# Storing the last output tile as two 64-partition transfers from two engines in an eight-core attention and expert kernel

## The chip, the cores and the metric

The kernel runs on the eight cores of one Trainium2 chip. Every core runs the same program on its own four of the 32 batch entries. The metric is the device time of the slowest core in microseconds, as the median of several runs.

## What is computed

Two layers of cross-attention with a feed-forward part behind each. A core has 4 x 64 = 256 rows of width 128 (its part of `x`).

```
x = x + xattn0(layernorm(x), ctx)      # 16 heads of 64, 64 queries and 64 keys for each batch entry
x = x + ffn0(layernorm(x))             # ternary weights 128 -> 512 -> 128, gelu
x = x + xattn1(layernorm(x), ctx)
x = x + experts(layernorm(x))          # 8 experts 128 -> 128, the best 2 mixed by their gates
return x
```

All of it is in float32. The last line's sum is what the kernel stores: `out` has the shape 2 x 128 x 128 on each core, 64 KB for each of two tiles.

## The kernel before

A core works on two tiles of 128 rows, `t` = 0 and 1, with rows on partitions. The work on TensorE is written out by hand in one order, kept in two tables (in which order products start and finish), and each product's result goes to one of eight PSUM banks. VectorE, ScalarE and GpSimd run hand-written lists of their own and wait on semaphores. None of this is touched by the change.

What matters here is how the program ends. The gated expert outputs of both tiles are summed in PSUM on TensorE, and the bias products (`add_biases(1)`, then `add_biases(0)`, L443) close the two sums, tile 1 first. Then:

- VectorE runs `add_halves(1)` (L959): it adds the sum of tile 1 in PSUM and a partial sum in SBUF, writes `y_out[:, 1, :]` and raises `y_ready[1]`. It is VectorE's last instruction.
- ScalarE runs `result_out(act, 0)` (L601): it copies the sum of tile 0 from PSUM to `y_out[:, 0, :]` and raises `y_ready[0]`. It is ScalarE's last instruction.
- SyncE, which has issued all loads but one by then (L242 to L255) and has only the stores left, waits for `y_ready[0]`, issues the store of tile 0 (L259), waits for `y_ready[1]`, issues the store of tile 1 (L259 again), and waits until `y_stored` has reached 32. Each store raises it by 16 in all when it has landed.
- L44 is a line of the language's own code: the jump at the end of each engine's list, with a drain of that engine and the closing barrier of all engines.

The one load that SyncE does not issue is that of `x` (L649), the first instruction of ScalarE. It is ScalarE's only transfer.

Of the kernel before, what the change touches and what calls it, by code (L numbers as in the profile page):

```python
# [7 lines left out]
def xattn_ffn_two_layers(nc, x, ctx_keys, wq, wk, wv, wo, w1, w2, we, small, out):  # L8
# [11 lines left out]
    P, T, D = x.shape  # L20
# [23 lines left out]
    with es:  # L44
        def sb(name, shape, dt=fp32):
            return es.enter_context(nc.sbuf_tensor(name, shape, dt))

        def sem(name):
            return es.enter_context(nc.semaphore(name))

        def per_tile(name):
            return [sem(f"{name}{t}") for t in range(T)]
# [59 lines left out]
        y_out = sb("y_out", [P, T, D])  # L112
# [23 lines left out]
        acc_step, y_ready, y_stored = per_tile("acc_step"), per_tile("y_ready"), sem("y_stored")  # L136
# [69 lines left out]
        def filled(engine, *name):  # L206

            if FINISH[name] >= filled_known.get(engine, 0):
                filled_known[engine] = FINISH[name] + 1
                engine.wait_ge(bank_filled, FINISH[name] + 1)  # L210
            return bank[bank_no(*name)]
# [26 lines left out]
        @block.sync  # L238
        def _(sp):

            half = slice(0, INNER // 2), slice(INNER // 2, INNER)
            sp.dma_start(ctx_keys_sb[:, :], ctx_keys).then_inc(ld_ctx_keys, 16)  # L242
            sp.dma_start(wq_sb[0][:, half[0]], wq[0][0]).then_inc(ld_q0[0], 16)
            sp.dma_start(wk_late[:, :], wk[0]).then_inc(ld_k0_late, 16)
            sp.dma_start(wq_sb[0][:, half[1]], wq[0][1]).then_inc(ld_q0[1], 16)
            sp.dma_start(w1_in[:, :], w1).then_inc(ld_w1, 16)
            sp.dma_start(w2_in[:, :, :], w2).then_inc(ld_w2, 16)
            sp.dma_start(wv_sb[0][:, :], wv[0]).then_inc(ld_v[0], 16)
            sp.dma_start(small_sb[:, :], small).then_inc(ld_small, 16)
            sp.dma_start(wk_next[:, :], wk[1]).then_inc(ld_k1, 16)  # L250
            sp.dma_start(wo_sb[0][:, :, :], wo[0]).then_inc(ld_o[0], 16)
            sp.dma_start(wv_sb[1][:, :], wv[1]).then_inc(ld_v[1], 16)
            sp.dma_start(wq_sb[1][:, :], wq[1]).then_inc(ld_q1, 16)
            sp.dma_start(wo_sb[1][:, :, :], wo[1]).then_inc(ld_o[1], 16)
            sp.dma_start(we_sb[:, :, :], we).then_inc(ld_e, 16)  # L255

            for t in range(T):
                sp.wait_ge(y_ready[t], 1)
                sp.dma_start(out[t], y_out[:, t, :]).then_inc(y_stored, 16)  # L259
            sp.wait_ge(y_stored, 16 * T)  # L260

        @block.tensor
        def _(pe):
# [330 lines left out]
        def gates_out(engine, t):  # L594
            src = filled(engine, "gT", t)
            move_out(engine, gateT[:, t, :], src[0:E, 0:P], "gT", t)

        def result_out(engine, t):
            rest = filled(engine, "sum", t)
            if engine is nc.scalar:  # L600
                engine.activation(y_out[:, t, :], rest[:, 0:D], ACT.Copy).then_inc(y_ready[t], 1)  # L601
            else:
                engine.tensor_copy(y_out[:, t, :], rest[:, 0:D]).then_inc(y_ready[t], 1)
# [13 lines left out]
        def _(act):  # L617
# [105 lines left out]
            gated(1, 7)  # L723
            gates_out(act, 1)
            result_out(act, 0)

        @block.gpsimd
        def _(pool):
# [388 lines left out]
```

## Time and profile before

| | |
|---|---|
| time before, median of 3 runs | 68.36 us (68.24 to 68.58) |
| time of the profiled execution | 68.28 us |
| its span, slowest core (core 2) | 66.5 us |
| spans of the eight cores | 65.2 to 66.5 us |
| granted TensorE clock, every core | 1.000 |
| TensorE busy | 62.3 us, 94% of the span |
| transfers | 5.22 MB read, 0.13 MB written |

The span goes from the first to the last instruction of a core; the time is 1.78 us longer than the span of the slowest core, for what lies before and behind it. A row of the profile gives the engine (PE is TensorE, DVE VectorE, ACT ScalarE, SP SyncE; a `q` behind the name is the engine's own instruction queue, which issues transfers), the line of the kernel, the operation and what it writes and reads. Times are microseconds from the start of the span.

### The profile page before, as it was taken

How to read it: one execution, taken by the hardware profiler on the slowest of the kernel's cores; microseconds unless marked ns; L12 is line 12 of the kernel's file. 1: busy time of each engine (PE TensorE's matmuls, PEld its weight loads, DVE VectorE, ACT ScalarE, POOL GpSimd, SP SyncE). 2: the span in 40 equal slices, each digit the busy share in tenths (PEclk: the TensorE clock that was granted, in tenths of full speed). 3: DMA queues.
4: the chain of work that ended last, by engine and by line, in shares of the span. 5: the costliest groups of instructions: out<-in, count | busy, mean ns of one | idle time of the engine just before them, and what ended most of it. 6: DMA issues, size and time to landing. Idle time of an engine off the chain costs nothing.

```text
span 66.5 us, 2029 instructions; the slowest of 8 cores (65.2 to 66.5 us)
## 1 busy us (share of the span) xinstructions
PE 62.3 (94%) x823; PEld 48.5 (73%) x823; DVE 44.5 (67%) x139; ACT 35.3 (53%) x84; POOL 18.1 (27%) x42
## 2 busy tenths in 40 slices
PE   4999899999999999899999999999999999999930
PEld 1337598989564898787698988785589797586920
DVE  0017702997999699999653388987989658584610
ACT  3500250772768693658436768985771461697110
POOL 5117300006074252801425050066056030300000
PEclk9999999999999999999999999999999999999999
DMA  0698998999997100000000000000000000000002
GB/s 0 162 268 253 328 268 228 245 251 219 254 357 281 47 0 0 15 0 0 0 0 0 0 0 10 5 0 0 0 10 0 0 10 0 0 0 0 0 0 79
DMA packets 2296, 5.47 MB, mean 82 GB/s; under 512 B 272, under 2 KB 656, under 8 KB 2288
## 3 DMA queue, kind: packets, MB, share of 16 engines
q1 hardware_dynamic: 2144, 5.22, 28.5%
q8 instruction: 6, 0.10, 0.6%
q10 hardware_dynamic: 144, 0.13, 0.6%
q14 instruction: 2, 0.02, 0.1%
HBM read 5.22 MB, written 0.13 MB: 80 GB/s over the span
## 4 chain that ended last, share of the span: by engine, by line
PE 87%; DVE 6%; issue 2%; ACT 1%; POOL 0%; POOLq 0%
PE bank L323 11%; PE bank L298 11%; PE bank L309 11%; PE bank L374 9%; PE bank L274 7%; PE bank L337 7%; PE bank L418 5%; PE bank L361 5%; PE bank L347 4%; PE bank L434 4%; PE bank L383 3%; PE bank L392 3%; DVE tern_gt L874 2%; PE bank L315 2%; DVE oT L557 1%
## 5 line engine op out<-in xcount | busy, mean ns | idle before, releaser
L613 POOL TENSOR_TENSOR probs<-probs,row_inv 128x512 f32<-128x512 f32 x8 | 8.5, 1058 | 20.8 <-DVE row_inv L847 20.8
L323 PEld LDWEIGHTS bank<-xnT,wq_sb 128*128 128x128 f32 x64 | 7.9, 192 | 1.2 <-issue 1.0
L828 DVE TENSOR_REDUCE row_max<-bank 128x4 f32<-128x256 f32 x16 | 6.0, 417 | 4.0 <-PE bank L337 4.0
L323 PE MATMUL bank<-xnT,wq_sb 128*128 128x128 f32 x64 | 8.3, 278 | 0.3 <-ACT xnT L555 0.3
L374 PE MATMUL bank<-wo_sb,oT 128*128 128x128 f32 x64 | 8.4, 280 | 0.2 <-DVE oT L557 0.2
L731 POOL TENSOR_TENSOR ln_rs<-ln_ve,neg_half 128x1 f32<-128x1 f32 x8 | 4.8, 597 | 12.0 <-DVE ln_ve L804 12.0
L374 PEld LDWEIGHTS bank<-wo_sb,oT 128*128 128x128 f32 x64 | 7.6, 192 | 0.5 <-DVE oT L557 0.3
L622 ACT ACTIVATE probs<-probs 128x512 f32<-128x512 f32 x8 | 5.0, 627 | 3.1 <-DVE probs L834 3.1
L361 PEld LDWEIGHTS bank<-pT,v 64*64 64x64 f32 x256 | 4.5, 134 | 2.2 <-issue 1.9
L555 ACT ACTIVATE xnT<-bank 128x128 f32<-128x128 f32 x6 | 1.7, 277 | 8.1 <-PE bank L315 8.0
L555 ACT ACTIVATE pT<-bank 128x512 f32<-128x512 f32 x7 | 4.1, 598 | 3.5 <-PE bank L347 3.4
L834 DVE TENSOR_TENSOR probs<-bank,row_max 128x256 f32<-128x256 f32 x16 | 5.8, 403 | 0.0
L274 PE MATMUL bank<-one 128*128 128x512 bf16 x11 | 4.9, 632 | 0.9 <-POOL one L755 0.9
L841 DVE TENSOR_REDUCE row_sum<-probs 128x8 f32<-128x512 f32 x8 | 5.4, 680 | 0.3
L361 PE MATMUL bank<-pT,v 64*64 64x64 f32 x256 | 5.3, 223 | 0.1
L337 PEld LDWEIGHTS bank<-kT,qT 64*64 64x64 f32 x256 | 4.3, 134 | 1.4 <-issue 0.8
L555 ACT ACTIVATE qT<-bank 128x512 f32<-128x512 f32 x7 | 4.1, 592 | 1.9 <-PE bank L323 1.9
L337 PE MATMUL bank<-kT,qT 64*64 64x64 f32 x256 | 5.1, 223 | 0.0
L798 DVE BATCH_NORM_STATS2 ln_st<-x_res 128x6 f32<-128x128 f32 x8 | 2.3, 293 | 4.0 <-DMA x_res<-in_x 3.8
L555 ACT ACTIVATE oT<-bank 128x256 f32<-128x256 f32 x12 | 4.0, 380 | 1.5 <-PE bank L361 1.3
L347 PE MATMUL bank<-ident,probs 128*128 128x128 f32 x32 | 4.8, 277 | 0.0
L555 ACT ACTIVATE kT<-bank 128x512 f32<-128x512 f32 x6 | 3.5, 596 | 2.1 <-PE bank L298 2.1
(97 smaller groups left out, 111.6 us busy)
## 6 DMA issues: line engine op xcount, KB each, us to landing
wo_sb<-in_L_xattn_Wo SPq DMA_DIRECT2D x2, 512.0 KB, 13.9
wv_sb<-in_L_xattn_Wv SPq DMA_DIRECT2D x2, 384.0 KB, 11.2
wq_sb<-in_L_xattn_Wq SPq DMA_DIRECT2D x2, 256.0 KB, 5.8
w_in<-in_L_ffn_W SPq DMA_DIRECT2D x2, 256.0 KB, 6.3
wq_sb<-in_L_xattn_Wq SPq DMA_DIRECT2D x1, 512.0 KB, 14.0
we_sb<-in_L_ffn_We SPq DMA_DIRECT2D x1, 512.0 KB, 16.1
wk_next<-in_L_xattn_Wk SPq DMA_DIRECT2D x1, 384.0 KB, 10.7
ctx_keys_sb<-in_ctx_keys SPq DMA_DIRECT2D x1, 288.0 KB, 3.9
```

Of the source, the lines that this page charges most:

```text
L274: pe.matmul(dst[:, :], one16[:, :].to_broadcast([P, P]), one16[:, :].to_broadcast([P, BANK]), start=True, stop=True)
L298: last = pe.matmul(dst[:, n * TOKENS:(n + 1) * TOKENS], w, cT[:, :], start=True, stop=True)
L309: finish(pe.matmul(dst[:, :].rearrange("k (j d) -> k j d", j=HP), keys_of, w[:, p, :, :], start=True, stop=True), "v", l, t, p)
L323: last = pe.matmul(dst[:, n * P:(n + 1) * P], wq_sb[l][:, j * P:(j + 1) * P], xnT[2 * l][:, t, :], start=True, stop=True)
L337: last = pe.matmul(dst[a][b * NQ:(b + 1) * NQ, n * NK:(n + 1) * NK], qT[t][p * DH:(p + 1) * DH, j, b * NQ:(b + 1) * NQ], kT[l][p * DH:(p + ...
L347: last = pe.transpose(dst[:, n * P:(n + 1) * P], probs[t][:, i * HALF + n, :, :], ident[:, :])
L361: last = pe.matmul(dst[b][p * DH:(p + 1) * DH, n * NQ:(n + 1) * NQ], v[l][a * NK:(a + 1) * NK, t, p, j, :], pT[t][a * NK:(a + 1) * NK, j, ...
L374: last = pe.matmul(dst[:, 0:D], oT[t][:, j, :], wo_sb[l][:, j, :], start=(j == 0), stop=(j == HP - 1))
L555: engine.activation(dst, src, ACT.Copy).then_inc(free(*name), 1)
L613: engine.tensor_tensor(e, e, r.unsqueeze(2).to_broadcast([P, 2 * HALF, NK]), ALU.mult).then_inc(probs_ready[i][t], 1)
L828: dve.tensor_reduce(row_max[:, l, t, i, a, :], src[a], axis=AX.X, op=ALU.max).then_inc(max_ready[i][t], 1)
L834: dve.tensor_tensor(probs[t][:, i * HALF:(i + 1) * HALF, a, :], src[a], row_max[:, l, t, i, a, :].unsqueeze(2).to_broadcast([P, HALF, NK]) ...
```

## The change

The loop over the two stores is written out. SyncE still stores tile 0 whole, and then only partitions 0 to 63 of tile 1. ScalarE gets the other half: after its last activation it waits for `y_ready[1]` and issues the store of partitions 64 to 127. SyncE's closing wait counts three transfers.

```diff
-            for t in range(T):
-                sp.wait_ge(y_ready[t], 1)
-                sp.dma_start(out[t], y_out[:, t, :]).then_inc(y_stored, 16)
-            sp.wait_ge(y_stored, 16 * T)
+            sp.wait_ge(y_ready[0], 1)
+            sp.dma_start(out[0], y_out[:, 0, :]).then_inc(y_stored, 16)
+            sp.wait_ge(y_ready[1], 1)
+            sp.dma_start(out[1][0:P // 2], y_out[0:P // 2, 1, :]).then_inc(y_stored, 16)
+            sp.wait_ge(y_stored, 16 * (T + 1))
...
             gated(1, 7)
             gates_out(act, 1)
             result_out(act, 0)
+            act.wait_ge(y_ready[1], 1)
+            act.dma_start(out[1][P // 2:], y_out[P // 2:, 1, :]).then_inc(y_stored, 16)
```

The end of SyncE's list, as a difference (a minus is before, a plus is the changed kernel; sizes are partitions x elements, and the brackets name the semaphores waited on):

```order
 L254 DMA wo_sb<-in_L_xattn_Wo 128x1024
 L255 DMA we_sb<-in_L_ffn_We 128x1024
-L259 DMA out<-y_out 128x128 [waits y_ready0]
-L259 DMA out<-y_out 128x128 [waits y_ready1]
+L258 DMA out<-y_out 128x128 [waits y_ready0]
+L260 DMA out<-y_out 64x128 [waits y_ready1]
 L44 UNCONDITIONAL_BRANCH [waits y_stored]
```

SyncE keeps two stores in the same places behind the same waits; the second has 64 partitions in place of 128.

The end of ScalarE's list before:

```order
L646 ACTIVATE acc<-bank,gate_rs 128x128 [waits gate_ready0]
L646 ACTIVATE acc<-bank,gate_rs 128x128 [waits gate_ready1]
L555 ACTIVATE gateT<-bank 8x128 [waits bank_filled]
L601 ACTIVATE y_out<-bank 128x128 [waits bank_filled]
L44 UNCONDITIONAL_BRANCH
```

And in the changed kernel, where every line number behind the first edit is higher by one:

```order
L647 ACTIVATE acc<-bank,gate_rs 128x128 [waits gate_ready0]
L647 ACTIVATE acc<-bank,gate_rs 128x128 [waits gate_ready1]
L556 ACTIVATE gateT<-bank 8x128 [waits bank_filled]
L602 ACTIVATE y_out<-bank 128x128 [waits bank_filled]
L728 DMA out<-y_out 64x128 [waits y_ready1]
L44 UNCONDITIONAL_BRANCH
```

ScalarE gets one more instruction, a store behind its last activation; nothing else in its list has moved.

## Rows read from the trace of the kernel before

**Rows 1.** Spans and granted clock of the cores.
```profile
core 2: 66.5 us, clock 1.000
core 3: 65.2 us, clock 1.000
```

**Rows 2.** The page: the chain that ended last, shares by engine.
```profile
PE 87%; DVE 6%; issue 2%; ACT 1%; POOL 0%; POOLq 0%
```

**Rows 3.** Timeline from 63.0 us: start, us, engine, line, instruction, idle before it.
```profile
63.04 0.71 PE L443 MATMUL bank<-small_sb,gateT 8*128 8x128 f32 x4
63.63 0.29 DVE L959 TENSOR_TENSOR y_out<-bank,acc 128x128 f32<-128x128 f32 x1 [0.95 <-PE bank L443]
63.78 0.28 ACT L601 ACTIVATE y_out<-bank 128x128 f32<-128x128 f32 x1 [1.71 <-PE bank L443]
64.08 0.82 SPq L259 DMA_DIRECT2D out<-y_out  x2
```

**Rows 4.** Instructions of L259: duration in ns min/median/max, first and last start.
```profile
L259 SPq DMA_DIRECT2D out<-y_out x2: 347/389/431, 64.1 to 64.5; - x2
```

**Rows 5.** Waits of SyncE's queue: us in total, times, longest.
```profile
SPq L259 <- ACT y_out L601: 56.1, 1, 56.1
SPq L44 <- DMA out<-y_out: 1.2, 1, 1.2
SPq L44 <- PEq L44: 0.2, 1, 0.2
```

**Rows 6.** Transfers: line, queue, count, KB each, median us from issue to landing.
```profile
ctx_keys_sb<-in_ctx_keys SPq DMA_DIRECT2D x1, 288.0 KB, 3.9
...
x_res<-in_x ACTq DMA_DIRECT2D x1, 128.0 KB, 4.0
out<-y_out SPq DMA_DIRECT2D x2, 64.0 KB, 1.6
```

**Rows 7.** Instructions of L44, the end of the program.
```profile
L44 DVEq DRAIN  x1: 303/303/303, 63.7 to 63.7; - x1
L44 ACTq DRAIN  x1: 306/306/306, 63.8 to 63.8; - x1
L44 SPq COMPARE_BRANCH  x1: 33/33/33, 66.1 to 66.1; - x1
L44 SPq DRAIN  x1: 7/7/7, 66.3 to 66.3; - x1
L44 SPq EVENT_SEMAPHORE  x1: 17/17/17, 66.4 to 66.4; - x1
```

**Rows 8.** Windows of 0.1 us: busy of each engine, clock, DMA share, GB/s.
```profile
64.80:64.90 0.10, 0.00 (x0) 0.00 (x0) 0.00 (x0) 0.00 (x0) 0.00 (x0) 1.00 0.00 0
64.90:65.00 0.10, 0.00 (x0) 0.00 (x0) 0.00 (x0) 0.00 (x0) 0.00 (x0) 1.00 0.41 113
65.00:65.10 0.10, 0.00 (x0) 0.00 (x0) 0.00 (x0) 0.00 (x0) 0.00 (x0) 1.00 1.01 295
65.10:65.20 0.10, 0.00 (x0) 0.00 (x0) 0.00 (x0) 0.00 (x0) 0.00 (x0) 1.00 0.76 213
65.20:65.30 0.10, 0.00 (x0) 0.00 (x0) 0.00 (x0) 0.00 (x0) 0.00 (x0) 1.00 0.15 36
65.30:65.40 0.10, 0.00 (x0) 0.00 (x0) 0.00 (x0) 0.00 (x0) 0.00 (x0) 1.00 0.02 5
65.40:65.50 0.10, 0.00 (x0) 0.00 (x0) 0.00 (x0) 0.00 (x0) 0.00 (x0) 1.00 0.62 174
65.50:65.60 0.10, 0.00 (x0) 0.00 (x0) 0.00 (x0) 0.00 (x0) 0.00 (x0) 1.00 1.08 307
65.60:65.70 0.10, 0.00 (x0) 0.00 (x0) 0.00 (x0) 0.00 (x0) 0.00 (x0) 1.00 0.57 154
65.70:65.80 0.10, 0.00 (x0) 0.00 (x0) 0.00 (x0) 0.00 (x0) 0.00 (x0) 1.00 0.07 16
65.80:65.90 0.10, 0.00 (x0) 0.00 (x0) 0.00 (x0) 0.00 (x0) 0.00 (x0) 1.00 0.00 0
```

**Rows 9.** Timeline from 0 us: the issues of both queues at the start.
```profile
0.72 0.41 ACTq L649 DMA_DIRECT2D x_res<-in_x  x1
0.73 0.39 SPq L242 DMA_DIRECT2D ctx_keys_sb<-in_ctx_keys  x1
1.17 0.42 SPq L243 DMA_DIRECT2D wq_sb<-in_L_xattn_Wq  x1
```

## The prediction

> **What bounds the kernel now.** I read the spans and clocks first. Core 2 is the slowest with 66.5 us, the fastest core has 65.2, and the clock is 1.000 on both [rows 1]. The chain that ended last is 87% TensorE [rows 2], so TensorE's order of work sets the time of everything up to the last product. The change leaves that order alone. It touches only what comes after the last product, and that tail is short enough to read instruction by instruction.
>
> The tail begins where the bias products end, 63.04 + 0.71 = 63.75 us [rows 3]. VectorE writes tile 1 of `y_out` from 63.63 to 63.92, and ScalarE writes tile 0 from 63.78 to 64.06. So tile 1 is ready 0.14 us before tile 0, but SyncE asks for tile 0 first. Its long wait of 56.1 us ends with ScalarE's write [rows 5], at 64.08. It then issues the two stores, which take 0.82 us together [rows 3], the second starting at 64.5 [rows 4]. I place it at 64.49, half of the 0.82 later. A store lands 1.6 us after its issue [rows 6]: tile 0 at about 64.08 + 1.6 = 65.68, tile 1 at 64.49 + 1.6 = 66.09. The jump of SyncE at 66.1 [rows 7] agrees with the second, and its wait for that landing was 1.2 us [rows 5]. Then 0.4 us of drain and barrier follow up to 66.5 [rows 1, 7]. Of the span, therefore, the last 66.5 - 64.08 = 2.4 us belong to SyncE and its stores, and the piece that can change is the 1.6 us between the issue of the last store and its landing.
>
> What fills this 1.6 us? In windows of 0.1 us the engines of the DMA show two bursts [rows 8]. One starts after 64.9 and is over by 65.4, the other starts at 65.4 and is over by 65.8. Nothing moves from 64.49 to about 65.4 for the second store, which is 0.9 us of start-up. Then the burst takes some 0.35 us, and from its end near 65.75 to 66.09 another 0.35 us pass before SyncE goes on. Only the middle piece has to do with size.
>
> **The change part by part, against the profiled execution (68.28 us, span 66.5).**
>
> *SyncE's first store.* It has the same wait and the same size: nothing.
>
> *SyncE's second store.* Its issue still comes behind the first, so it starts at 64.49 again. The start-up of 0.9 us and the 0.35 us behind the burst are taken as the same. The burst gets smaller. The shares of its windows add up to 0.62 + 1.08 + 0.57 + 0.07 = 2.34, times 0.1 us, so each of the 16 engines is busy for 0.234 us on average with 64 KB [rows 8]. Half of the bytes and half of the rows should need half of it: **-0.12 us**. From below the saving is nothing (a half store takes as long as a whole one) and from above it is the whole time by which the last landing can move before the first store's landing sets the end: 66.09 - 65.68 = 0.41 us. I take 0.12, since the burst is the only piece in the rows that grows with bytes.
>
> *SyncE's own issue.* The two issues took 347 and 431 ns [rows 4]. The issues of the loads take 0.39 to 0.42 for rows of different number and size [rows 9]. A shorter issue of the half store would help only if its landing counted from the issue's end. I take nothing; at most half of one issue, 0.2 us, and that is inside the 0.41 above.
>
> *ScalarE's store.* When does it start? ScalarE's drain at the end, the instruction behind the last activation, starts at 63.8, when that activation has only just begun, and takes 306 ns, through to its end [rows 3, 7]. So ScalarE's queue gets past an activation before it is finished, and what holds the store is `y_ready[1]`, raised at 63.92. The store is issued between 63.92 and 64.08, and I take 63.95. ScalarE's other transfer shows the price of an issue there, 0.41 us [rows 9]. Nothing is queued behind it but the drain and the barrier, which wait for SyncE until 66.4 in any case [rows 7]; that is the cover, and it is 2 us thick. With a landing of 1.6 us the store is in at 63.95 + 1.6 = 65.55, ahead of both of SyncE's. It takes nothing from the gain as long as it lands before SyncE's half does at 66.09 - 0.12 = 65.97, that is within 2.0 us.
>
> *The meeting on the DMA engines.* ScalarE's half would come to them at about the time of tile 0's burst. Together they keep each engine busy for 0.235 + 0.117 = 0.35 us (the first burst's shares add up to 2.35 [rows 8]). Starting at 64.8 to 64.9 they are done by 65.3, before SyncE's half arrives at 65.4. So the half on the path finds the engines free: nothing, at most 0.1 us if the two are spread out more.
>
> *The closing wait.* It counts to 48 instead of 32 and ends with the last of three landings: nothing by itself.
>
> The sum is -0.12 us: 68.28 - 0.12 = 68.16 for an execution like the profiled one. That one is 0.08 below the median of 68.36, so the median should come to 68.24. All cores have the same tail, so the slowest moves like the others.
>
> **A rule weighed against the rows.** By the rows a burst of 64 KB keeps the engines busy for 0.234 us, and I have let a half of it take a half. The Trainium skill, page "SBUF — State Buffer", section "Door 1: The DMA port swizzle (why `[64,N]` ≈ `[32,N]`)", says that a transfer's rate goes with the ports that its partitions reach, and that 64 partitions reach only 8 of the 16. By that rule the half burst would take as long as the whole, and the sum would be zero in place of -0.12. No row here has a transfer of 64 partitions, so the trace of before can't decide; it is a rival below.
>
> **The rivals.**
>
> 1. *A half store is no quicker than a whole one.* The burst of SyncE's half takes its 0.35 us as before, because something other than bytes sets it. The rows speak for this as far as 1.25 of the 1.6 us have nothing to do with size; against it, the engines show a share of 1.0 in the middle of each burst [rows 8], so they look limited by their own work. Then the end stays: 68.36 us. This is also what the skill's rule above would give.
>
> 2. *The two queues share what turns an issue into packets.* At the start both queues issued at the same moment, 0.72 and 0.73 [rows 9], and ScalarE's 128 KB landed after 4.0 us while SyncE's 288 KB took 3.9 [rows 6]: the smaller transfer was not the earlier one, though their issues went side by side in 0.41 and 0.39. If one unit serves them in turn and takes 0.41 us for each, ScalarE's half goes from 63.95 to 64.36, tile 0 from 64.36 to 64.77, and SyncE's half begins at 64.77 in place of 64.49: +0.28, less 0.12 for the smaller burst, +0.16. The median would be 68.36 + 0.16 = 68.52. With halves served in half the time the delay is below 0.1 and the result near 68.3. The words of the Trainium skill, page "DMA: Bandwidth & Descriptors", section "Issuing engines are not separate DMA queues", go in the same direction: a second issuing engine only saves the first one's issue time, since all transfers run on the same 16 DMA engines.
>
> 3. *ScalarE's store lands last, and the kernel gets slower.* This is the case on the other side. ScalarE's queue has been idle since its one load. If its store needed the 4.0 us which that load took [rows 6], it would land at 63.95 + 4.0 = 67.95, 1.86 us behind the present end: 70.2 us. It decides from a landing time of 2.14 us on (66.09 - 63.95). Against it stands SyncE's queue, which had waited for 56.1 us [rows 5] and whose stores landed in 1.6 all the same, and the load was one among many while the stores are alone.
>
> 4. *The half lands much sooner than the sum says.* If landing time went with bytes altogether, the half would land 0.8 us after its issue, at 65.29, and tile 0 at 65.68 would set the end: -0.41 us, 67.95. Against it speak the 0.9 us without any movement ahead of a burst.
>
> **How the numbers follow.** I give the forecast (-0.12) a chance of 0.45, rival 1 (no change) 0.20, rival 2 (+0.16 and below) 0.22, rival 3 (slower) 0.05, rival 4 (-0.41) 0.04, and 0.04 to what I haven't thought of, half on each side. The likeliest gives 68.24, and I say 68.25. A measurement of this kernel tells a change of about 0.5% (0.34 us) from none: its three runs lie between 68.24 and 68.58. So the forecast and rivals 1 and 2 all count as no change, 0.87 together, of which I take 0.04 away because runs scatter (half to each side). Faster is rival 4 with 0.04, the unknown 0.02 and scatter 0.02, 0.08. Slower is rival 3 with 0.05, the unknown 0.02 and scatter 0.02, 0.09. The range goes from 68.0, a little above rival 4's 67.95, to 68.65, which is rival 2 with 0.13 of scatter on top. It leaves out rival 3, rival 4 and the unknown, 0.13.
>
> **What the profile of the changed kernel would show.** Right, if ScalarE's store is issued at 0.03 to 0.15 us after VectorE's write of `y_out` ends, if SyncE's two issues stay some 0.4 us apart and start 0.02 after ScalarE's write, if the shares of the last burst add up to about 1.2 in place of 2.34, and if SyncE's jump comes some 1.9 us after its first issue in place of 2.0. Rival 1 would show the same 1.6 us from the second issue to landing. Rival 2 would show the last burst starting more than 0.9 us after its issue, rival 3 a wait of SyncE that ends with the ScalarE queue's transfer, rival 4 a wait that ends with tile 0's. The prediction fails if the time moves by more than 0.4 us either way, because nothing but rival 3 or something outside the tail could do that.

## The result and the profile after

The changed kernel takes 68.58 us in the median of 22 runs, the kernel before 68.36 in 22 runs. The ratio is 1.0036 with an interval of 1.002 to 1.0051: **0.25 us slower** (0.14 to 0.35). The time lies inside the range of 68.0 to 68.65 and counts as no change by the bound of 0.5%, but its direction is clear of the scatter, and it is not the forecast one. The ratio is taken over undisturbed runs, so it leaves out the two executions of the kernel before that took 77.1 and 76.36 us.

The profiled execution after took 68.33 us. Its fastest core and its slowest:

```profile
core 1: 65.3 us, clock 0.999
...
core 4: 66.5 us, clock 1.000
```

The span of 66.5 us is that of before [rows 1], so this one execution shows no loss as a whole. Cores differ by over 1 us in how long they take to the last product, and this hides 0.2 us in the tail. The tail has to be measured from a point of its own. I take the time from the end of ScalarE's write of tile 0 to the end of the span, **the tail** from here on. Before it is 66.5 - (63.78 + 0.28) = 2.44 us [rows 1, 3].

The timeline of the changed kernel from 63 us (core 4), as in [rows 3]:

```profile
62.87 0.71 PE L444 MATMUL bank<-small_sb,gateT 8*128 8x128 f32 x4
63.46 0.29 DVE L962 TENSOR_TENSOR y_out<-bank,acc 128x128 f32<-128x128 f32 x1 [0.96 <-PE bank L444]
63.62 0.28 ACT L602 ACTIVATE y_out<-bank 128x128 f32<-128x128 f32 x1 [1.71 <-PE bank L444]
63.79 0.54 ACTq L728 DMA_DIRECT2D out<-y_out  x1
63.92 0.35 SPq L258 DMA_DIRECT2D out<-y_out  x1
64.31 0.53 SPq L260 DMA_DIRECT2D out<-y_out  x1
```

The tail is now 66.5 - 63.90 = 2.6 us. Worked out on every core from the trace, it is 2.43 to 2.45 us before and 2.64 to 2.66 after, medians 2.44 and 2.65: **+0.21 us on all eight cores**. Most of the measured 0.25 us is there. ScalarE's issue starts at 63.79, 0.04 after VectorE's write has ended (63.75) and while its own activation is still running. SyncE's two issues start 0.39 us apart, as before. What is new is that both half stores take 0.53 to 0.54 us to issue, where the whole store in SyncE's second place took 0.43 [rows 4].

The transfers, after (compare [rows 6]), and SyncE's last wait and its jump (compare [rows 5, 7]):

```profile
out<-y_out SPq DMA_DIRECT2D x1, 64.0 KB, 2.0
out<-y_out ACTq DMA_DIRECT2D x1, 32.0 KB, 1.8
out<-y_out SPq DMA_DIRECT2D x1, 32.0 KB, 1.8
```

```profile
SPq L44 <- DMA out<-y_out: 1.3, 1, 1.3
```

```profile
L44 SPq COMPARE_BRANCH  x1: 33/33/33, 66.2 to 66.2; - x1
```

Half the bytes land in 1.8 us where the whole tile took 1.6. ScalarE's store is in at 63.79 + 1.8 = 65.6 and is not the last; SyncE's own half is in at 64.31 + 1.8 = 66.1, and the jump follows at 66.2. The 2.0 beside tile 0 is that of this core and of core 5; on the other six tile 0 lands 1.8 us after its issue and ScalarE's half 1.7. None of these is the last landing.

The windows of 0.1 us after, as in [rows 8]:

```profile
64.80:64.90 0.10, 0.00 (x0) 0.00 (x0) 0.00 (x0) 0.00 (x0) 0.00 (x0) 1.00 0.89 256
...
65.20:65.30 0.10, 0.00 (x0) 0.00 (x0) 0.00 (x0) 0.00 (x0) 0.00 (x0) 1.00 0.18 36
65.30:65.40 0.10, 0.00 (x0) 0.00 (x0) 0.00 (x0) 0.00 (x0) 0.00 (x0) 1.00 0.00 0
65.40:65.50 0.10, 0.00 (x0) 0.00 (x0) 0.00 (x0) 0.00 (x0) 0.00 (x0) 1.00 0.10 20
65.50:65.60 0.10, 0.00 (x0) 0.00 (x0) 0.00 (x0) 0.00 (x0) 0.00 (x0) 1.00 0.59 128
65.60:65.70 0.10, 0.00 (x0) 0.00 (x0) 0.00 (x0) 0.00 (x0) 0.00 (x0) 1.00 0.72 144
65.70:65.80 0.10, 0.00 (x0) 0.00 (x0) 0.00 (x0) 0.00 (x0) 0.00 (x0) 1.00 0.15 36
```

Read them beside the issues. The long first burst, up to 65.3, holds tile 0 and ScalarE's half. The DMA engines then stand still for at least 0.1 us. SyncE's half, issued at 64.31, starts to move just before 65.5: a start-up of 1.17 us, counted from the start of the issue, where the whole store before had 0.92. Its shares add up to 1.56, or 0.156 us for each engine, against 0.234 for the whole tile. So the engines' mean work falls by 0.08 and not by 0.12 us.

The tail gains even less than that, because SyncE waits for the last packet, and the mean work of the 16 engines doesn't say when that one moves. The packets of the trace give the pieces of the last store on cores 0, 2, 4 and 6 of each profile, in us:

| | before | after |
|---|---|---|
| issue | 0.43 | 0.53 |
| end of the issue to the first packet | 0.49 | 0.64 |
| first packet to the end of the last | 0.36 | 0.31 |
| from there to SyncE's jump | 0.37 | 0.38 |

The change is +0.10 + 0.15 - 0.05 + 0.01 = **+0.21 us**, which is the whole loss of the tail. On the other four cores the two bursts of before run into each other and can't be parted.

### The profile page after: what moved, and what is told of

It reads as the page before. It is cut to its first block, busy times and chain, and to the rows that moved or that the text cites. A ratio compares the mean times of both kernels' runs of the same rounds, so it can differ in the third digit from the quotient of the medians.

```text
span 66.5 us, 2030 instructions; the slowest of 8 cores (65.3 to 66.5 us)
## 1 busy us (share of the span) xinstructions
PE 62.1 (93%) x823; PEld 48.4 (73%) x823; DVE 44.6 (67%) x139; ACT 35.3 (53%) x84; POOL 18.1 (27%) x42
## 4 chain that ended last, share of the span: by engine, by line
PE 86%; DVE 6%; issue 2%; ACT 1%; POOL 0%; POOLq 0%
PE bank L324 11%; PE bank L299 11%; PE bank L310 11%; PE bank L375 9%; PE bank L275 7%; PE bank L338 7%; PE bank L419 5%; PE bank L362 5%; PE bank L348 4%; PE bank L435 4%; PE bank L384 3%; PE bank L393 3%; DVE tern_gt L877 2%; PE bank L316 2%; DVE oT L558 1%
```

## The experiments

Two theories could explain a late half. **Theory A** is rival 2 of the prediction: two queues that issue at the same time hold each other up. **Theory B** came up only with the issue of 0.53 us in the profile: a store of 64 partitions is slower by itself. From here on "tail" is the one defined above; the recorded expectations sometimes count from SyncE's first store instead, which is 0.03 us less. The edits are shown against the changed kernel, except in "SyncE's stores in the other order", "Both tiles in one store" and the two probes, where they are against the kernel before; every ratio is to the kernel before.

### The half store without ScalarE's

```diff
-            sp.wait_ge(y_stored, 16 * (T + 1))
+            sp.wait_ge(y_stored, 16 * T)
...
-            act.wait_ge(y_ready[1], 1)
-            act.dma_start(out[1][P // 2:], y_out[P // 2:, 1, :]).then_inc(y_stored, 16)
```

> The changed kernel without ScalarE's store: SyncE stores tile 0 and partitions 0 to 63 of tile 1, and the other half of tile 1 is not stored at all. From SyncE's first store to the end of the span it was 2.42 us before and 2.62 us in the changed kernel. Theory A (the two queues are served in turn, and ScalarE's store holds up SyncE's half): with ScalarE's store gone the half starts 0.9 us after its issue again and is shorter, so about 2.3 us from the first store to the end, and an issue of 0.43 us as before. Theory B (a store of 64 partitions is itself slower to issue and to start): the issue stays at 0.53 us, the half lands 1.8 us after its issue, and 2.6 us to the end.

This kernel leaves the upper half of tile 1 unstored. Measured: ratio to before 1.0013 (0.9979 to 1.0047), which can't tell a loss of 0.2 us from none. The trace can. Its timeline (core 0):

```profile
64.17 0.35 SPq L258 DMA_DIRECT2D out<-y_out  x1
64.56 0.53 SPq L260 DMA_DIRECT2D out<-y_out  x1
```

and its windows around the half's burst:

```profile
65.60:65.70 0.10, 0.00 (x0) 0.00 (x0) 0.00 (x0) 0.00 (x0) 0.00 (x0) 1.00 0.00 0
65.70:65.80 0.10, 0.00 (x0) 0.00 (x0) 0.00 (x0) 0.00 (x0) 0.00 (x0) 1.00 0.35 72
65.80:65.90 0.10, 0.00 (x0) 0.00 (x0) 0.00 (x0) 0.00 (x0) 0.00 (x0) 1.00 0.82 174
```

With no second queue at work the half store still takes 0.53 us to issue and doesn't move before 65.7, over 1.1 us after its issue. The tail is 2.64 us in the median of the cores, that of the changed kernel. Theory A falls as the cause of the loss: taking ScalarE's store away gives nothing back.

### Both halves issued by SyncE

```diff
             sp.dma_start(out[1][0:P // 2], y_out[0:P // 2, 1, :]).then_inc(y_stored, 16)
+            sp.dma_start(out[1][P // 2:], y_out[P // 2:, 1, :]).then_inc(y_stored, 16)
             sp.wait_ge(y_stored, 16 * (T + 1))
...
-            act.wait_ge(y_ready[1], 1)
-            act.dma_start(out[1][P // 2:], y_out[P // 2:, 1, :]).then_inc(y_stored, 16)
```

> SyncE issues all three stores, tile 0 and then the two halves of tile 1; ScalarE issues none. With one queue there is nothing for two queues to share. Theory A: the first half is as early as a whole store was, each issue takes 0.4 us, and the third store is issued about 0.45 us later than the second, so 2.42 - 0.1 + 0.45 = 2.75 us from the first store to the end. Theory B: each half's issue takes 0.53 us, the last half is issued 0.58 after the one before it and starts late, 2.62 + 0.58 = 3.2 us.

Measured: 69.19 us, ratio 1.0118 (1.0078 to 1.0158), which is +0.81 us, from four runs. The issues:

```profile
64.53 0.53 SPq L260 DMA_DIRECT2D out<-y_out  x1
65.10 0.57 SPq L261 DMA_DIRECT2D out<-y_out  x1
```

The tail is 3.28 us, +0.84. From SyncE's first store that is 3.25 us; theory B said 3.2 and theory A 2.75. The two halves take 0.53 and 0.57 us to issue. So in the change ScalarE's queue did hide one issue of a half, but that issue was there only because the tile had been cut.

### Tile 1 whole by ScalarE

```diff
             sp.wait_ge(y_ready[0], 1)
             sp.dma_start(out[0], y_out[:, 0, :]).then_inc(y_stored, 16)
-            sp.wait_ge(y_ready[1], 1)
-            sp.dma_start(out[1][0:P // 2], y_out[0:P // 2, 1, :]).then_inc(y_stored, 16)
-            sp.wait_ge(y_stored, 16 * (T + 1))
+            sp.wait_ge(y_stored, 16 * T)
...
-            act.dma_start(out[1][P // 2:], y_out[P // 2:, 1, :]).then_inc(y_stored, 16)
+            act.dma_start(out[1], y_out[:, 1, :]).then_inc(y_stored, 16)
```

> Both stores whole, tile 0 by SyncE and tile 1 by ScalarE, which has it ready first. Theory A (the queues are served in turn, about 0.4 us each): ScalarE's store is issued 0.13 us before SyncE's, the later served of the two starts about 0.4 us late, so it lands at about the same time as the second store before: 2.3 to 2.5 us from SyncE's first store to the end, time within 0.2% of before. Theory B (only 64 partitions are slow, the queues work side by side): both land about 1.6 us after their issue, 2.0 us from SyncE's store to the end, 0.4 us (0.6%) faster than before.

Measured: 68.1 us, ratio **0.996 (0.9931 to 0.9989)**, 0.27 us faster than before.

```profile
64.04 0.35 ACTq L726 DMA_DIRECT2D out<-y_out  x1
64.17 0.35 SPq L258 DMA_DIRECT2D out<-y_out  x1
```

```profile
out<-y_out ACTq DMA_DIRECT2D x1, 64.0 KB, 1.6
out<-y_out SPq DMA_DIRECT2D x1, 64.0 KB, 1.8
```

The two issues overlap and neither gets longer: 0.35 us each. Seven of eight cores have a tail of 2.07 to 2.21 us, one 2.28, with a median of 2.09: 0.35 less than before. Theory A had 2.3 to 2.5 from SyncE's first store, theory B 2.0, and it is 2.06. The two bursts now run together on the engines, and SyncE's store lands after 1.67 to 1.70 us on six cores, where the first store of before took 1.55 to 1.58. (On cores 0 and 1 it takes 1.80 and 1.87; there the time behind the burst is longer.) So the queues do meet, at a price near 0.1 us and not the 0.41 of a queue served in turn, and the 0.39 us by which the second store started behind the first is gone. The Trainium skill, page "DMA: Bandwidth & Descriptors", section "Issuing engines are not separate DMA queues", says that a second issuing engine saves only the time of the issue, which is usually small beside the transfer. The trace agrees on what is saved; here it was 0.35 us beside a transfer of 1.6.

The same kernel once more, beside a later experiment:

> The kernel with tile 0 stored whole by SyncE and tile 1 whole by ScalarE once more, beside the split at 96. Its first run ended 2.09 us after the last write of the result against 2.44 before, at a ratio of 0.996. Expected again: 2.1 us and 0.3 to 0.5% faster than before, 0.2 to 0.5% faster than the split at 96.

Measured: 68.16 us, ratio 0.9974 (0.9951 to 0.9997), faster again; the intervals of the two measurements overlap widely. Beside the split at 96 below, measured with it, the medians are 0.25 us or 0.4% apart, as expected. The tail is as expected only on half of the cores of the profiled execution: 2.07 to 2.09 us on cores 0, 1, 4 and 5, but 2.39 to 2.44 on cores 2, 3, 6 and 7. The issues and bursts of these four are the same; what is longer is the time from the end of the burst to SyncE's jump. What delays that on four cores is open, and so is how often it happens.

### SyncE's stores in the other order

```diff
-            for t in range(T):
+            for t in (1, 0):
                 sp.wait_ge(y_ready[t], 1)
```

> The kernel before with SyncE's two stores in the other order: tile 1, ready 0.14 us earlier, goes first. Both theories: the first issue starts 0.14 us earlier against ScalarE's last write, the second about 0.41 later than that, so the end comes 0.1 to 0.15 us earlier, 0.2% faster, which a measurement hardly tells; both issues near 0.35 and 0.43 us by their place. If the issue of a store depended on which tile it is, the durations would swap.

Measured: ratio 0.9981 (0.996 to 1.0002), not told from no change. The issues start at 63.83, ahead of the end of ScalarE's write at 63.94, and take 0.35 and 0.43 us by their place and not by their tile. The tail's median is 2.35, 0.09 less, but the cores lie between 2.29 and 2.45.

### Both tiles in one store

```diff
-            for t in range(T):
-                sp.wait_ge(y_ready[t], 1)
-                sp.dma_start(out[t], y_out[:, t, :]).then_inc(y_stored, 16)
-            sp.wait_ge(y_stored, 16 * T)
+            sp.wait_ge(y_ready[0], 1)
+            sp.wait_ge(y_ready[1], 1)
+            sp.dma_start(out.rearrange("t p d -> p t d"), y_out[:, :, :]).then_inc(y_stored, 16)
+            sp.wait_ge(y_stored, 16)
```

> SyncE waits for both tiles and stores them in one transfer of 128 partitions of 1 KB in two pieces; ScalarE issues none. A rule of one issue in place of two would give the landing of 1.6 us plus about 0.2 for the doubled burst after one issue, 2.44 - 0.41 + 0.2 = 2.25 us from the last write to the end, 0.3% faster than before; if the pattern with three dimensions costs in the issue what 64 partitions did (0.1 to 0.3 us), it is even with before.

Measured: ratio 0.997 (0.9949 to 0.9991), tail 2.28, 0.16 less than before. The issue takes 0.40 us, and the landing is this:

```profile
out<-y_out SPq DMA_DIRECT2D x1, 128.0 KB, 1.9
```

By the tail, one issue fewer is worth about half of what a second queue gave; the two ratios don't tell them apart. The landing comes 0.3 us later than that of one tile and not the 0.2 expected: on the cores 0, 2, 4 and 6 the burst is 0.22 longer, and its start-up is 0.91 us in place of 0.85.

### What makes 64 partitions slow: two probes

The first probe puts ten stores one after another into the stretch in which none of the kernel's own transfers runs. One of them:

```diff
+            sp.dma_start(out[0][0:96], x_res[0][0:96, 0, :]).then_inc(probe, 16)
+            sp.wait_ge(probe, 32)
```

> The kernel before with ten extra stores by SyncE in the time when no transfer runs (after the last load, while the other engines compute), each issued only when the one before has landed. They write rows of x to the place of the result, which the real stores overwrite later. In order: 128 partitions of 512 B, 96, the lower 64, the upper 64, 32, 16, then 128 partitions of 256 B, 64 partitions of both tiles (1 KB each), 128 partitions of both tiles, and 128 of 512 B again. Theory A (two queues disturb each other) expects 0.35 us for every issue and a landing of 1.6 us that falls a little with size. Theory B (the half store is slow by itself) expects for 64 partitions an issue near 0.54 us, as ScalarE's took, and a landing near 1.8 us; if the number of partitions alone does it, then 64 partitions of 1 KB are slow too and 128 of 256 B are quick; if the bytes do it, 128 of 256 B are slow. 32 and 16 show whether it grows with fewer partitions, 96 whether it is there between.

SyncE's queue on core 0, start and issue time, in the order of the text above:

```profile
22.60 0.35 SPq L260 DMA_DIRECT2D out<-x_res  x1
24.17 0.34 SPq L262 DMA_DIRECT2D out<-x_res  x1
25.71 0.55 SPq L264 DMA_DIRECT2D out<-x_res  x1
28.73 0.47 SPq L266 DMA_DIRECT2D out<-x_res  x1
30.53 0.33 SPq L268 DMA_DIRECT2D out<-x_res  x1
31.94 0.32 SPq L270 DMA_DIRECT2D out<-x_res  x1
33.30 0.35 SPq L272 DMA_DIRECT2D out<-x_res  x1
34.78 0.65 SPq L274 DMA_DIRECT2D out<-x_res  x1
36.90 0.40 SPq L276 DMA_DIRECT2D out<-x_res  x1
...
```

The third, fourth and eighth are the ones with 64 partitions, and they take 0.55, 0.47 and 0.65 us. 16 and 32 partitions take 0.32 and 0.33, 96 takes 0.34, and 128 partitions of 256 B, with the bytes of the half store, 0.35. Two pieces for each of 128 partitions take 0.40, and the tenth store, which is the first one again, 0.34. Each store is issued when the one before has landed, so the distance of two starts is issue to landing and on: 1.57 us for 128 partitions, 1.54 for 96, **1.80 for 64 (the upper half)**, 1.41 for 32, 1.36 for 16, 1.49 for 128 of 256 B. The lower half's 3.02 isn't counted: transfers of another queue hold up its burst, which lasts 0.97 us where the upper half's lasts 0.29. A smaller store is quicker, step by step, and 64 stands out: half-way between 32 and 96 would be 1.48, so it is 0.3 us late. The packets say where: the upper half's first one moves 1.13 us after the start of the issue, those of 16, 32, 96 and 128 partitions after 0.82 to 0.85.

The second probe asks in which way 64 is special:

> The kernel before with eleven extra transfers by SyncE between the loads and the result, one at a time as in the first probe: 64 partitions of 512 B three times in a row, 64 of 256 B, 48, 80, 112 and 60 partitions of 512 B, then two loads of x into SBUF of 64 and of 128 partitions of 512 B, and 64 partitions from SBUF to SBUF. The first probe had 0.55 and 0.47 us of issue for 64 partitions, and 0.32 to 0.35 for 16, 32, 96 and 128. If only the first such store pays (something fetched once), the second and third take 0.35. If it is what 64 rows cost in whatever form, all with 64 take 0.47 or more, and 48, 80 and 112 take 0.34. If it is four rows to each of the DMA engines, 60 partitions are slow as well. If it is a store's matter, the load of 64 is quick.

```profile
23.11 0.55 SPq L260 DMA_DIRECT2D out<-x_res  x1
25.22 0.47 SPq L262 DMA_DIRECT2D out<-x_res  x1
...
29.81 0.47 SPq L266 DMA_DIRECT2D out<-x_res  x1
31.53 0.35 SPq L268 DMA_DIRECT2D out<-x_res  x1
32.98 0.34 SPq L270 DMA_DIRECT2D out<-x_res  x1
34.49 0.32 SPq L272 DMA_DIRECT2D out<-x_res  x1
36.04 0.38 SPq L274 DMA_DIRECT2D out<-x_res  x1
37.44 0.52 SPq L276 DMA_DIRECT2D probe_in<-in_x  x1
39.42 0.37 SPq L278 DMA_DIRECT2D probe_in<-in_x  x1
42.87 0.50 SPq L280 DMA_DIRECT2D probe_in<-x_res  x1
```

The first of three equal stores pays 0.08 us once, but the second stays at 0.47, and so does the third, at 27.00. 64 partitions of 256 B cost the same 0.47 (L266). 48, 80 and 112 partitions take 0.35, 0.34 and 0.32, and 60 partitions 0.38. A load of 64 takes 0.52 where a load of 128 takes 0.37, and 64 within SBUF takes 0.50. So it is the row count of 64 in every direction and at either row length. The neighbours 60 and 80 are quick, and with 60 goes the thought that four rows for each of 16 engines are the trouble. No count between 60 and 80 but 64 was tried. Why the issue of 64 rows is slow stays open; the pieces above show that the time is spent in the issue and in the start-up behind it, and no further on.

### The split without 64

```diff
-            sp.dma_start(out[1][0:P // 2], y_out[0:P // 2, 1, :]).then_inc(y_stored, 16)
+            sp.dma_start(out[1][:, 0:D // 2], y_out[:, 1, 0:D // 2]).then_inc(y_stored, 16)
...
-            act.dma_start(out[1][P // 2:], y_out[P // 2:, 1, :]).then_inc(y_stored, 16)
+            act.dma_start(out[1][:, D // 2:], y_out[:, 1, D // 2:]).then_inc(y_stored, 16)
```

> The changed kernel with tile 1 cut by columns: each of the two stores takes all 128 partitions and 256 B of each. The bytes and the engines are those of the change, only the number of partitions is whole. From the last write of the result to the end of the span it was 2.44 us before and 2.65 in the changed kernel. If 64 partitions are the cause (theory B), the issues are 0.35 and 0.43 us again and the end comes 2.3 to 2.45 us after the last write; if 32 KB or the third store are the cause, it stays near 2.65.

Measured: ratio 0.9995 (0.9972 to 1.0018), tail 2.37. Issues (core 2):

```profile
63.53 0.35 ACTq L728 DMA_DIRECT2D out<-y_out  x1
63.67 0.35 SPq L258 DMA_DIRECT2D out<-y_out  x1
64.06 0.43 SPq L260 DMA_DIRECT2D out<-y_out  x1
```

and the burst of SyncE's half:

```profile
64.90:65.00 0.10, 0.00 (x0) 0.00 (x0) 0.00 (x0) 0.00 (x0) 0.00 (x0) 1.00 0.07 13
65.00:65.10 0.10, 0.00 (x0) 0.00 (x0) 0.00 (x0) 0.00 (x0) 0.00 (x0) 1.00 0.78 171
65.10:65.20 0.10, 0.00 (x0) 0.00 (x0) 0.00 (x0) 0.00 (x0) 0.00 (x0) 1.00 0.66 135
65.20:65.30 0.10, 0.00 (x0) 0.00 (x0) 0.00 (x0) 0.00 (x0) 0.00 (x0) 1.00 0.06 10
```

The start-up is 0.92 us again. The shares add up to 1.57, as those of the half of 64 partitions did (1.56).

And cut at partition 96:

```diff
-            sp.dma_start(out[1][0:P // 2], y_out[0:P // 2, 1, :]).then_inc(y_stored, 16)
+            sp.dma_start(out[1][0:96], y_out[0:96, 1, :]).then_inc(y_stored, 16)
...
-            act.dma_start(out[1][P // 2:], y_out[P // 2:, 1, :]).then_inc(y_stored, 16)
+            act.dma_start(out[1][96:], y_out[96:, 1, :]).then_inc(y_stored, 16)
```

> The changed kernel with tile 1 cut at partition 96 in place of 64: SyncE stores 96 partitions, ScalarE 32, both of which the first probe showed quick (issues of 0.34 and 0.33 us, landing 1.5 and 1.4). If the slow 64 is the whole of the change's loss (theory B), the end comes 2.44 us after the last write of the result less a little for the burst, 2.38 to 2.44, and the time is that of before within 0.2%. If splitting over two queues costs something by itself (theory A), it stays at 2.65 and 0.3% slower.

Measured: ratio 1.0009 (0.9992 to 1.0027), tail 2.45 in the median (2.42 to 2.48 by core). ScalarE's issue takes 0.36 us, and SyncE's second is (core 3):

```profile
64.63 0.43 SPq L260 DMA_DIRECT2D out<-y_out  x1
```

Both keep three stores, two queues and the bytes of tile 1. With the 64 gone the issues are 0.35 and 0.43 again, and the loss of 0.21 us is gone with it. So the 64 is the cause of the loss, and neither the third store nor the second queue. What a split has to give is between 0 and 0.07 us of tail.

## Why the prediction was wrong

- **SyncE's first store, the same wait and start:** right. It starts at 63.92, 0.02 behind ScalarE's write, and the engines move from 64.8.
- **The burst of the half, -0.12 us:** the right sign, mis-sized. I took the mean work of an engine for the length of the burst. The mean work fell by 0.08 us (0.156 against 0.234), but from the first packet to the end of the last it is 0.31 us against 0.36, so -0.05. Where a split has nothing else against it the tail gains 0.07 (by columns) or nothing (at 96).
- **"The start-up of 0.9 us and the 0.35 us behind the burst are taken as the same":** this is the step that failed. The start-up of a 64-partition store is 1.17 us, +0.25, with or without a second queue beside it. The piece behind the burst did stay the same (0.37 and 0.38). With the burst that makes +0.25 - 0.05 + 0.01 = +0.21, the tail as measured. SyncE's jump came 2.3 us after its first issue, where I had said 1.9.
- **SyncE's own issue, nothing, or up to 0.2 us of gain:** failed the same way, and on the side that I had not bounded. The issue grew from 0.43 to 0.53 us; this 0.10 is a part of the 0.25 above. I had looked at loads of 96 and 128 partitions [rows 9] and taken it that the issue doesn't depend on the row count. For these two it doesn't. I gave a bound for a shorter issue and none for a longer one, though no row had 64 partitions. Rows 9 also show only three of the fifteen loads: on the same core three later ones, of 96 and 128 partitions, took 0.61 to 0.74 us to issue, so longer issues were there to be seen.
- **ScalarE's store ahead of the path:** right. It was issued 0.04 us after VectorE's write (0.03 forecast), landed in 1.8 in place of 1.6 (1.7 on six of the cores), and was not the last. Rival 3 is out.
- **The meeting of ScalarE's half and tile 0's burst, nothing:** right for the path. The engines are idle in the window from 65.3 to 65.4. Tile 0 itself lands 0.2 us later than before on six cores and 0.4 on two, but nothing waits for it.
- **Rival 1 (no quicker half, 68.36)** and the rule of the Trainium skill beside it, that a transfer's rate goes with the ports that its partitions reach (page "SBUF — State Buffer", section "Door 1: The DMA port swizzle (why `[64,N]` ≈ `[32,N]`)"), do not give the loss. The half did take two thirds of the whole burst's engine time, 0.156 of 0.234 us, but the half by columns, which has all 128 partitions, took as much (0.157). So this is no sign of the rule, though no clean test of it either, as the rows of that half are 256 B long. In the first probe, with nothing beside it, the upper half came to 0.116 us an engine against 0.214 for the whole tile. Rival 1 comes near the truth for the length of the burst (-0.05), and misses the start-up as the forecast does.
- **Rival 2 (queues served in turn, 68.52)** had the nearest number and even the sign that I said it would show, a burst that starts more than 0.9 us after its issue. Its mechanism is refuted: the same late burst comes with no second queue, and two whole stores on two queues end 0.35 us earlier than on one. That its number came so close is chance.
- **Rival 4** needed a landing that goes with bytes. It is out: 16 partitions, an eighth of the bytes, still need 1.36 us from start to start in the probe.

## What to carry to other kernels

At the end of a program the last transfer is nearly all fixed time, here 1.25 of 1.6 us, so splitting it by bytes has almost nothing to win; what can be won is an issue that waits behind another issue on the same queue. Give each of the last stores its own issuing engine, or make them one store: the tail got 0.35 and 0.16 us shorter here (0.3 to 0.4% of the time), and 0.21 longer with the split. Read what a smaller burst can give from its first and last packet and not from the mean work of the engines. And when an edit brings a shape that the trace has never shown, bound its issue and its start-up on the slow side too, or put that shape into an idle stretch of the kernel and read it there, as the two probes did.

## What was not expected of the hardware

- On a quiet queue a store of 64 rows takes 0.47 us to issue (0.55 the first time), and one of 16, 32, 48, 60, 80, 96, 112 or 128 rows 0.32 to 0.38. From its start to that of the next it takes about 0.3 us longer than the sizes around it at 512 B a row, and 0.2 longer than 128 rows at 256 B. Its issue is slow from HBM (0.52) and within SBUF (0.50) too. With 1 KB in two pieces for each of the 64 partitions it is 0.65.
- The second of two stores issued back to back by one queue takes 0.43 us to issue, the first 0.35 [rows 4]; on two queues both take 0.35 at the same time.
- ScalarE issues a transfer while its last activation is still running, 0.04 us after the semaphore that it waits for.
- The time from the end of a burst to the jump of the waiting queue is not constant from core to core: in the second profile of the kernel with two whole stores it was 0.3 us longer on four of the eight cores.
- Two bursts of 64 KB each that meet on the DMA engines cost the later one about 0.1 us.
